# T's block-diagonal operand filled by DMA instead of by VectorE and ScalarE, in a one-core gated delta-rule block

## The edit

Two buffers `tblk` are zeroed once. The four quadrants' blocks are copied into the diagonal by four DMAs for each group, issued by SyncE, in place of the masked writes by ScalarE and VectorE. The lane is innermost in `tf`, `tt` and `tblk`, so that one copied run is 32 x 16 elements (1 KB); TensorE then reads a weight's 128 columns at a step of 16 elements. `tt` moves to the part of `regI` in which the gram matrix lies, and the second `tblk` takes the place of the old `tt`.

```diff
-        tf = kk[:, :, :, :].rearrange("p w g n -> p (w g n)").rearrange("p (l i) -> p l i", i=C)
+        tf = kk[:, :, :, :].rearrange("p w g n -> p (w g n)").rearrange("p (i l) -> p i l", i=C)
...
-        tt = regI[:, 3 * part:4 * part].bitcast(F16).rearrange("p (z l i) -> p z l i", z=2, i=C)
+        tt = regI[:, 2 * part:3 * part].bitcast(F16).rearrange("p (r z i l) -> p z r i l", r=G4, z=2, i=C)
+        tblk = [sb("tblk0", [P, 2, Q4, C, UN], F16)[:, :, :, :, :],
+                regI[:, 3 * part:4 * part].bitcast(F16).rearrange("p (z q i u) -> p z q i u", z=2, q=Q4, i=C)]
...
-        tblk = sb("tblk", [P, 2, UN, Q4, C], F16)
...
+        def sp_t_blocks(sp, c):
+            for r in range(G4):
+                sp.wait_ge(tl_split, c * LQ + r // RH + 1)
+                sp.sem_inc(sp_passed, 1)
+                sp.wait_ge(u_filled, floor0(c * G4 + r - 1))
+                for q in range(Q4):
+                    hp = slice(q * C, (q + 1) * C)
+                    sp.dma_start(tblk[r % 2][hp, :, q, :, :].rearrange("p z i u -> p z (i u)"),
+                                 tt[hp, :, r, :, :].rearrange("p z i u -> p z (i u)")).then_inc(tb_loaded[r % 2], 16)
...
-            pe.wait_ge(thi_ready, c * G4 + r + 1)
-            pe.wait_ge(tlo_ready, c * G4 + r + 1)
+            pe.wait_ge(tb_loaded[r % 2], (c * RH + r // 2 + 1) * 16 * Q4)
...
-                                  lambda z: tblk[:, z, u, :, :].rearrange("p q i -> p (q i)"),
+                                  lambda z: tblk[r % 2][:, z, :, :, u].rearrange("p q i -> p (q i)"),
...
             act.wait_ge(lanes_ready, a)
+            for i in range(2):
+                act.wait_ge(tb_loaded[i], floor0(a - 1) * RH * 16 * Q4)
...
                 act.wait_ge(t_turned, c * LQ + h + 1)
+                act.wait_ge(lanes_ready, last_lanes(c))
...
-                nc.scalar.activation(tt[:, 0, ls, :], tf[:, ls, :], ACT.Copy).then_inc(th_split, 1)
-
-        def act_t_blocks(act, c, r):
-            act.wait_ge(u_filled, c * G4 + r)
-            act.wait_ge(th_split, c * LQ + r // RH + 1)
-            for q in range(Q4):
-                ins = nc.scalar.activation(tblk[:, 0, :, q, :], tt[:, 0, r * UN:(r + 1) * UN, :], ACT.Copy,
-                                           scale=quad_col[:, q:q + 1])
-            ins.then_inc(thi_ready, 1)
+                rs = slice(h * RH, (h + 1) * RH)
+                nc.scalar.activation(tt[:, 0, rs, :, :], tf[:, :, ls].rearrange("p i (r l) -> p r i l", r=RH), ACT.Copy).then_inc(th_split, 1)
...
-                V.transpose(tf[:, h * lanes_of:(h + 1) * lanes_of, :].rearrange("p l i -> p i l"),
+                V.transpose(tf[:, :, h * lanes_of:(h + 1) * lanes_of],
                             tl[:, :, h, :]).then_inc(t_turned, 1)
...
-                V.tensor_tensor(tt[:, 1, ls, :], tf[:, ls, :], tt[:, 0, ls, :], ALU.subtract).then_inc(tl_split, 1)
-
-        def dve_t_blocks(dve, c, r):
-            dve.wait_ge(u_filled, c * G4 + r)
-            dve.wait_ge(tl_split, c * LQ + r // RH + 1)
-            for q in range(Q4):
-                ins = V.tensor_scalar(tblk[:, 1, :, q, :], tt[:, 1, r * UN:(r + 1) * UN, :], quad_col[:, q:q + 1],
-                                      None, ALU.mult)
-            ins.then_inc(tlo_ready, 1)
+                rs = slice(h * RH, (h + 1) * RH)
+                V.tensor_tensor(tt[:, 1, rs, :, :], tf[:, :, ls].rearrange("p i (r l) -> p r i l", r=RH),
+                                tt[:, 0, rs, :, :], ALU.subtract).then_inc(tl_split, 1)
...
+            dve.wait_ge(setup_low, 1)
+            for t in tblk:
+                ins = V.memset(t.rearrange("p z q i u -> p (z q i u)"), 0.0)
+            ins.then_inc(tblk_clear, 1)
```

More of the change, by code:

```diff
@@ L216, in gated_delta_block @@
         th_split, tl_split = sem("th_split"), sem("tl_split")
+        tb_loaded = [sem("tb_loaded0"), sem("tb_loaded1")]
+        tblk_clear, sp_passed = sem("tblk_clear"), sem("sp_passed")
         sh_ready, sblk_ready, ksqs_done = sem("sh_ready"), sem("sblk_ready"), sem("ksqs_done")
         rj_ready, rh_ready, r_ready = sem("rj_ready"), sem("rh_ready"), sem("r_ready")
-        thi_ready, tlo_ready = sem("thi_ready"), sem("tlo_ready")
         u_filled, uh_ready, ublk_ready = sem("u_filled"), sem("uh_ready"), sem("ublk_ready")
@@ L272, in mm3, with last_lanes @@
             return ins
+        def last_lanes(c):
+            return capped(c + 2, CHUNKS)
+        def sp_t_blocks(sp, c):
[7 more added lines that the diff above has]
+                                 tt[hp, :, r, :, :].rearrange("p z i u -> p z (i u)")).then_inc(tb_loaded[r % 2], 16)
         def sp_load_a(sp, c, first=False):
@@ L760, in act_chunk @@
             act_t(act, c)
-            act_t_blocks(act, c, 0)
             act_u(act, c, 0)
-            act_t_blocks(act, c, 1)
             act_o(act, c, 0, d)
             act_u(act, c, 1)
-            act_t_blocks(act, c, 2)
             act_r(act, c, 2)
@@ L771, in act_chunk @@
                 act_gelu(act, c - 1, 1, [0, 1])
-            act_t_blocks(act, c, 3)
             act_r(act, c, 3)
@@ L1123, in dve_chunk @@
             dve_t(dve, c)
-            dve_t_blocks(dve, c, 0)
             dve_s_blocks(dve, c, 2)
             dve_u(dve, c, 0)
-            dve_t_blocks(dve, c, 1)
             dve_kj(dve, c, k, 1)
@@ L1130, in dve_chunk @@
             dve_u(dve, c, 1)
-            dve_t_blocks(dve, c, 2)
             dve_r(dve, c, k, 2)
@@ L1139, in dve_chunk @@
             dve_u(dve, c, 2)
-            dve_t_blocks(dve, c, 3)
             if d:
@@ L1261, in _ @@
             sp_load_a(sp, 2)
+            sp.wait_ge(tblk_clear, 1)
+            sp_t_blocks(sp, 0)
             sp_load_a(sp, 3)
+            sp_t_blocks(sp, 1)
             with sp.Fori(1, CHUNKS // 2 - 1) as p:
@@ L1268, in _ @@
                     sp_load_a(sp, c + 2)
+                    sp_t_blocks(sp, c)
             for c in range(CHUNKS - 2, CHUNKS + 2):
```

## What the kernel has to compute

```python
def _step(Sm, inputs):                       # gdn_attention, one token
    q_t, k_t, v_t, beta_t = inputs
    Sk = jnp.einsum('bhde,bhe->bhd', Sm, k_t)
    delta = v_t - Sk
    Sm = Sm + beta_t[..., None] * jnp.einsum('bhd,bhe->bhde', delta, k_t)
    return (Sm, jnp.einsum('bhde,bhe->bhd', Sm, q_t))
...
# _L0_attn_ref: rmsnorm, gdn_attention, residual, rmsnorm, gelu(h @ w1 + b1) @ w2 + b2, residual
x = x + _L0_attn_ref(_layernorm(x, axis=-1), ...)
# _L0_ffn_ref: x @ weight.T, plus the channels summed in groups of 64 @ disha
x = x + _L0_ffn_ref(_layernorm(x, axis=-1), L0_ffn_weight, L0_ffn_disha)
```

## Where the time went without the edit

| | |
|---|---|
| time before, median of 3 (range) | 2193.43 us (2191.71 to 2197.46) |
| the profiled execution's own time | 2193.16 us |
| its span | 2191.4 us |
| VectorE busy | 1833.9 us (84%) |
| TensorE matmul busy | 1355.9 us (62%) |
| GpSimd busy | 1183.9 us (54%) |
| ScalarE busy | 893.7 us (41%) |
| mean granted TensorE clock | 0.757 of full speed |

### One profiled run, no edit

How to read it: one execution, slowest core, us unless ns; L and a number is a source line. 1 busy time by engine, 2 the same in 40 slices (tenths; PEclk the granted TensorE clock), 3 DMA queues, 4 the chain that set the end, 5 groups by cost and what they waited for, 6 DMA issues and landing times.

```text
span 2191.4 us, 45305 instructions
## 1 busy us (share of the span) xinstructions
PE 1355.9 (62%) x17829; PEld 1021.5 (47%) x17829; DVE 1833.9 (84%) x3192; ACT 893.7 (41%) x1836; POOL 1183.9 (54%) x1211
## 2 busy tenths in 40 slices
PE   3423757565675855757566685756668575565686
PEld 2322545444454544445444464544455454444464
DVE  5699797988979798897978979798897989889562
ACT  3322534435353352535335253443535345253343
POOL 2669283663918457192754918367391745829300
PEclk8655868778686777878677696877868688796788
DMA  4000001001010000101001010000101000000000
GB/s 104 10 0 1 11 1 30 1 1 30 1 31 1 11 20 2 30 2 30 2 2 30 2 30 1 22 11 1 29 2 31 1 6 25 1 20 2 20 10 12
DMA packets 33415, 31.81 MB, mean 15 GB/s; under 512 B 5923, under 2 KB 32933, under 8 KB 33189
## 3 DMA queue, kind: packets, MB, share of 16 engines
q1 hardware_dynamic: 33188, 28.75, 5.1%
HBM read 20.34 MB, written 8.39 MB: 13 GB/s over the span
## 4 chain that ended last, share of the span: by engine, by line
DVE 38%; POOL 21%; issue 18%; PE 17%; ACT 5%; SPq 0%; DVEq 0%; POOLq 0%; DMA 0%; ACTq 0%
PE ps L270 14%; POOL regI L1211 9%; POOL prod L1207 9%; DVE tblk L949 5%; DVE kjb L977 5%; DVE ub L989 4%; DVE sblk L916 3%; DVE kblk L889 3%; DVE kqm L883 3%; DVE kk L935 3%; DVE regI L929 2%; DVE kj L973 1%; POOL regI L1192 1%; ACT tblk L649 1%; DVE ptmp L899 1%
## 5 line engine op out<-in xcount | busy, mean ns | idle before, releaser
L1211 POOL TENSOR_TENSOR regI<-regI,prod 128x62 f32<-128x62 f32 (+15 forms) x496 | 465.2, 938 | 38.9
L1207 POOL TENSOR_TENSOR prod<-regI 128x62 f32<-128x62 f32 (+15 forms) x496 | 441.1, 889 | 38.9
L1166 POOL TENSOR_TENSOR pt<-ptmp,pt 128x512 f16<-128x512 f32 x60 | 77.2, 1286 | 534.6 <-ACT pt L629 534.6
L270 PE MATMUL ps<-rr,tblk 128*128 128x16 f16 x3072 | 91.1, 174 | 375.3 <-issue 199.0
L270 PE MATMUL ps<-w,gg 128*128 128x256 f16 x1536 | 277.1, 358 | 0.0
L270 PEld LDWEIGHTS ps<-rr,tblk 128*128 128x128 f16 x3072 | 87.0, 104 | 385.2 <-issue 377.6
L270 PE MATMUL ps<-hd,w 128*128 128x256 f16 x1536 | 244.4, 329 | 2.4 <-DVE hd L1025 2.0
L655 ACT ACTIVATE rr<-rj 128x256 f16<-128x256 f32 x64 | 26.8, 418 | 509.0 <-DVE rj L961 508.2
L949 DVE TENSOR_SCALAR tblk<-regI,quad_col 128x512 f16<-128x512 f16 x256 | 224.3, 935 | 0.0
L270 PEld LDWEIGHTS ps<-w,gg 128*128 128x128 f16 x1536 | 185.8, 126 | 79.2 <-issue 22.2
L270 PEld LDWEIGHTS ps<-hd,w 128*128 128x128 f16 x1536 | 176.1, 118 | 48.9 <-DVE hd L1025 2.4
(11 more groups left out here) (150 smaller groups left out, 2871.5 us busy)
## 6 DMA issues: line engine op xcount, KB each, us to landing
xa<-in_L_attn_x_dram SPq DMA_DIRECT2D x64, 128.0 KB, 2.8
xd<-in_L_attn_x_dram SPq DMA_DIRECT2D x64, 128.0 KB, 2.6
out_dram<-xd SPq DMA_DIRECT2D x64, 128.0 KB, 2.3
regI<-in_L_attn_w_dram SPq DMA_DIRECT2D x2, 1024.0 KB
regI<-in_L_attn_wk_dram SPq DMA_DIRECT2D x1, 256.0 KB
regI<-in_L_attn_wq_dram SPq DMA_DIRECT2D x1, 256.0 KB
regI<-in_L_attn_wv_dram SPq DMA_DIRECT2D x1, 256.0 KB
regI<-in_L_ffn_weight_dram SPq DMA_DIRECT2D x1, 256.0 KB
```

What stands on the lines that cost most here:

```text
L270: ins = nc.tensor.matmul(out_, lh(a), rh(b), start=first and n == 0, stop=last and n == 2, skip_group_check=skip)
L1166: nc.gpsimd.tensor_tensor(p_part(1, k, r), ptmp[:, :, :, :], p_part(0, k, r), ALU.subtract).then_inc(p_ready, 1)
L1207: g.tensor_tensor(tmp, al[:, j + 1:C, :, j:j + 1].to_broadcast(shape), tl[:, j:j + 1, :, 0:cols].to_broadcast(shape), ALU.mult).then_inc(p ...
L1211: last = g.tensor_tensor(dst, dst, tmp, ALU.subtract)
```

## Measured

Run time went down by 3.4%.

| | before | after |
|---|---|---|
| time, median (range) | 2194.68 us (2191.71 to 2197.46) | 2119.48 us (2118.09 to 2124.82) |
| ratio, 95% interval | 1 | 0.9662 (0.964 to 0.9684) |
| span of the profiled execution | 2191.4 us | 2123.1 us |
| VectorE busy | 1833.9 us (84%) | 1656.8 us (78%) |
| VectorE waiting, sum of its waits for other engines | 327 us | 438 us |

The kernel is 75 us faster. VectorE's two rows carry the whole account: it has 177 us less to do and waits 111 us longer, together 66 us, and the span fell by 68.3 us.

The account below looks back on a forecast made before the run. VectorE was taken to bound the second half of each of 16 chunks; 11 + 1.3 - 1.4 - 4.5 - 2.7 was put at about 4 us a chunk, some 65 us, so 2128 us, range 2075 to 2210.

Parts of the forecast that it names:

- VectorE waits longer: VectorE, per chunk: 3.5 us of block building covered remaining TensorE waits, 1.4 us later matmul start, 2.7 us slower weight loads.
- The relief: Second half of each chunk: 14.6 us of block building leaves VectorE, about 11 us counts after waits for TensorE.
- The slower operations: Next chunk's fp16 VectorE operations: GpSimd's inverse reaches further into them and slows them, 4.5 us given back per chunk.
- The turn: VectorE's turn of T, now writing runs: falls from 3.6 toward 2.3 us, gaining 1.3 us per chunk.
- The copies: Block 0's four copies: about 4 us, matmuls start near 1069 instead of 1067.6, 1.4 us lost; other copies prefetched.
- The step of the weight load: TensorE's 48 loads of T, 1.36 us, double: 1.4 us added, exposed at two of four blocks, 2.7 us per chunk.
- The other side's case: Strided loads lose overlap, 104 ns each: 3.6 us more per block, three of four exposed, about 2260 us; slower: 0.21.

## Afterwards

### Why the prediction was right, and where its terms were not

**The main cause.** The kernel became 75 us faster, 2194.68 to 2119.48 us (ratio 0.9662, 0.964 to 0.9684), because VectorE, which was busy for 70.5 of the 75 us of a middle chunk's second half, no longer writes the low half of T's block operand: 224.3 us of its work. With just these writes and ScalarE's taken out of the kernel before, and nothing put in their place, it took 2056.5 us, 138 us less. The new way of filling the blocks gives back part of that.

**The sum.** Forecast was 2128 us, 65 us less, from about 4 us in each of 16 chunks. Its terms add up to 3.7 us, which is 59 us and 2134 us; rounding to 4 brought it nearer to the result. VectorE's rows in the two profiles give the same sum as measured, in us a chunk:

| | forecast | measured |
|---|---|---|
| block writes gone | 14.6 | 14.0 |
| the turn of T writes runs | 1.3 | 1.3 |
| other operations slower (measured with 0.2 for zeroing the two buffers) | -4.5 | -4.2 |
| VectorE waits longer | -7.6 (3.5 + 1.4 + 2.7) | -6.9 |
| sum | 3.8 | 4.2 |

4.2 us a chunk are 67 us, against the 68.3 us by which the span fell; the medians differ by 75 us, 4.7 us a chunk, as the profiled execution of the kernel after was the slowest of its four. So the mechanism held, and no large error was hidden by another. Term by term:

- *The relief.* The prediction took 3.5 us off the 14.6 us, as the block writes of group 0 (1.5 us) and half of those of group 1 (2 us) had covered waits for TensorE that would remain. Both waits came: VectorE waits 5.5 us for u of group 0 in the chunk shown, where it waited 0.5 us, and 1.5 us a chunk (24.7 us in all, 0.6 us before) for the state matmuls before it may write the next key blocks.
- *The slower operations.* Forecast 4.5 us, measured 4.2 us in the kernel after and 4.3 us with the writes alone taken out. The direction was argued; for the size the prediction had no row, so that it fits is in part luck. It spoke of fp16 operations, but one of the largest parts is the layer norm's fp32 scaling (18.0 us of 67.6).
- *The turn.* Forecast 1.3 us a chunk, 21 us. With the turn's writes as runs and nothing else changed, the kernel before took 2174.58 us, 20 us less, and the two turns of a chunk went from 1889 to 1217 ns each.
- *The copies.* Forecast: the first matmuls with T start 4 us after the first half of T's low part is ready, 1.4 us later than before. Counted from the start of VectorE's subtractions, which make that low part, they start after 5.3 to 5.7 us in all 16 chunks, where it was 3.83 us: 1.6 us later. Without the copies the kernel after took 2077.78 us, 42 us less (28 to 55), 2.6 us a chunk. That is more than 1.6 us because without copies TensorE also starts 2.6 us earlier than in the kernel before (1.27 us after the start of the subtractions). It is to be held against 1.4 + 1.5 us of the forecast, the late start and the wait that group 0's block writes had covered. Copies of groups 1 to 3 are hidden, as forecast: TensorE waits for a copy 16 times, once a chunk.
- *The step of the weight load.* This is the term that was most mis-sized. The load was forecast as doubled, without a row to show it, and exposed at two groups of four, 2.7 us a chunk. 48 loads went from 1.36 to 3.05 us, a factor of 2.24. With plain loads the kernel after took 2097.57 us, 22 us less, 1.4 us a chunk: one group is exposed, since in group 1 VectorE is still writing key blocks when u comes. The other side's case, loads at their own 104 ns and 2260 us, did not come about: 3.05 us for 48 is 64 ns each.

The wait for u of group 0 grew by 5.0 us, and the timeline accounts for it within 0.1 us: the matmuls start 1.6 us later, their loads take 1.7 us longer, and VectorE is there 1.7 us earlier (1.5 us of block writes gone, 0.3 us less for the state's blocks).

The Trainium skill, in "SBUF — State Buffer", section "Door 1: The DMA port swizzle (why `[64,N]` ≈ `[32,N]`)", states that SBUF is read in lines of 16 bytes and that each access which crosses to a new line pays. A step of 16 fp16 elements is 32 bytes, so every element lies in another line; the trace agrees as to direction, with 64 against 28 ns a load.

**The slower operations beside GpSimd.** With VectorE's part of a chunk shorter, the inverse on GpSimd, whose busy time stayed the same (1183.9 and 1185.2 us), reaches later operations: the layer norm's scaling went from 408 to 683 ns at the median, and to 409 ns again with eight steps of the inverse left out. Yet this does not explain why the gain is not larger. The same eight steps left out brought the kernel before 65 us and the kernel after 59.5 us, and with the short inverse in both the change is worth 67 us (2127.38 to 2059.94) against 75 us. Where slow operations went away, a wait for the recurrence's output partly took their place (10.0 to 29.3 us). The Trainium skill, in "SBUF — State Buffer", section "Who interferes with whom", states that VectorE and GpSimd share a pair of ports that one of them holds for a whole instruction, and that a VectorE instruction needs it in a two-port mode or with two inputs in SBUF. The trace agrees as to the slowing: four u blocks took 1.73 us before, in part beside the inverse's shortest steps, and 2.70 us after, beside longer ones. No run here shows the holding itself.

**What stays open.** The parts measured one by one add up to 138.5 + 20.4 - 41.7 - 21.9 = 95 us, 20 us more than the change brought. The prices depend on each other: copies and step together cost 83 us (138.5 + 20.4 - 75.2), but taken out one at a time they give back 42 and 22 us. The kernel after without copies and the kernel before without writes differ by the step, the turn and a few waits of ScalarE; the first is 21 us slower, which with the turn's 20 us makes the step cost about 42 us when there are no copies. The traces say why: without copies VectorE waits for u 33 times, at two groups a chunk, 29.2 us in all, and with plain loads as well once, 0.5 us. Copies and step taken out of the kernel after together were not tried, and the copies' price is the least certain.

### What to carry over

Work taken from the engine that bounds a stretch is worth what is left after the waits it covered; list them one by one. Price a replacement against one baseline. Against the old start, the copies cost 1.4 us and the first block write, which covered the same wait, is worth nothing; against a kernel with neither, the block write counts in full and the copies cost 2.6 us. Mixing the two counts a wait twice or not at all. Prices found by taking out one part at a time need not add up: the step of the weight load cost 22 us beside the copies and about 42 us without them. A prefetched copy costs nothing on the path, but the first of a chain has nothing to hide behind: here four issues and a landing, 4.0 us, once a chunk.

### What the runs showed of the hardware that was not expected

- The load of a 128x128 fp16 weight at a step of 32 bytes comes every 64 ns in a row of 48, against 28 ns with neighbouring elements, at the same granted clock of 0.50 (1.2 GHz) in both stretches. The stepped loads did not gain from the full clock: 48 took 3.05 us at 0.50 (from 1034.48 us in the kernel after) and 3.05 us at 1.00 (from 1055.84 us), while 48 plain ones took 1.36 and 1.29 us at these levels.
- A 32x32 transpose that writes at a step of 128 bytes took 1889 ns for 128x1024 fp32, and 1217 ns when it wrote neighbouring elements.
- A copy of 64 KB within SBUF in 1 KB runs landed 2.0 us after its issue, while SyncE's issue took 0.63 us each (2.53 us for four); the loads of 128 KB had been issued every 0.46 us (1.86 us for four).
- Leaving out GpSimd's last eight short steps, which took 12.2 us of a chunk beside VectorE (1116.0 to 1128.2 us in the trace of the kernel before), was worth 65 us there, where 38 us (2.4 us a chunk) had been expected from the operations beside them. VectorE's busy time fell by 68.6 us.
